# A state-space and attention block: new front, nine drives of the scan on GpSimd, constant rows of the stacks loaded by DMA

**Profiler page.** How to read it: one execution, slowest core, us unless ns; L and a number is a source line. 1 busy time by engine, 2 the same in 40 slices (tenths; PEclk the granted TensorE clock), 3 DMA queues, 4 the chain that set the end, 5 groups by cost and what they waited for, 6 DMA issues and landing times.

```text
span 251.0 us, 4514 instructions; the slowest of 8 cores (242.2 to 251.0 us)
## 1 busy us (share of the span) xinstructions
PE 192.5 (77%) x1387; PEld 95.8 (38%) x1387; DVE 149.9 (60%) x255; ACT 104.3 (42%) x166; POOL 73.1 (29%) x97
## 2 busy tenths in 40 slices
PE   6844997668888787890598996997799887796581
PEld 1311343223333223540344664544455455563131
DVE  1366999999999733300375786845568950441043
ACT  2176598636665005510002465545333337644200
POOL 0652577626898342020012212110200110100000
PEclk9996599999999979997555899999659999999555
DMA  5410000000000000158830000000000001000000
GB/s 108 163 67 0 3 0 0 4 0 0 1 0 1 0 3 0 53 177 154 149 58 1 3 5 4 1 5 4 0 3 2 4 0 25 2 3 14 0 0 10
DMA packets 5471, 6.45 MB, mean 26 GB/s; under 512 B 904, under 2 KB 4744, under 8 KB 5448
## 3 DMA queue, kind: packets, MB, share of 16 engines
q1 hardware_dynamic: 5224, 5.77, 10.0%
q10 hardware_dynamic: 224, 0.39, 0.4%
HBM read 4.54 MB, written 1.62 MB: 25 GB/s over the span
## 4 chain that ended last, share of the span: by engine, by line
PE 36%; DVE 22%; issue 20%; ACT 10%; DMA 7%; POOL 2%; DVEq 1%; SPq 1%; ACTq 0%; POOLq 0%
PE ps L1028 6%; PE ps L1064 6%; DVE ps L704 6%; PE ps L1046 5%; DVE part_max L781 5%; DVE state L712 5%; ACT state L586 4%; DMA k_stack<-qk_dram 3%; DMA xs<-xs_in 2%; PE ps L1119 2%; PE ps L887 2%; PE ps L1098 1%; PE ps L1032 1%; DVE state L866 1%; ACT decay L548 1%
## 5 line engine op out<-in xcount | busy, mean ns | idle before, releaser
L781 DVE TENSOR_REDUCE part_max<-ps 128x4 f32<-128x512 f32 x72 | 47.7, 687 | 29.3 <-PE ps L1032 24.4
L586 ACT ACTIVATE state<-ps 128x1024 f32<-128x1024 f32 x36 | 36.6, 1024 | 31.0 <-PE ps L1046 30.8
L1028 PE MATMUL ps<-k_stack,state 128*128 128x512 bf16 (+3 forms) x104 | 34.6, 371 | 14.8 <-DMA k_stack<-qk_dram 8.4
L427 POOL TENSOR_TENSOR read<-state,c_sb 128x512 f32<-128x512 f32 x28 | 36.0, 1288 | 20.5 <-DVE state L712 19.5
L943 PE MATMUL ps<-read,early 128*128 128x512 f32 x64 | 32.6, 595 | 1.2 <-DVE read L721 1.0
L479 POOL TENSOR_SCALAR_AFFINE_SELECT state<-state 128x1024 f32<-128x1024 f32 x8 | 8.7, 1092 | 66.0 <-ACT state L586 66.0
L925 PE MATMUL ps<-bc_parts,pick 128*128 128x512 bf16 x32 | 13.5, 421 | 14.9 <-DVE state L712 9.0
L1046 PE MATMUL ps<-state,k_stack 128*128 128x128 bf16 x288 | 24.1, 232 | 0.6 <-ACT state L586 0.6
L1064 PE MATMUL ps<-state,v_aug 128*32 128x128 f32 x576 | 22.6, 285 | 2.4 <-ACT state L586 1.9
L548 ACT ACTIVATE decay<-dt,a_neg 128x512 f32<-128x512 f32 x32 | 22.9, 723 | 1.5 <-DVE state L712 1.3
L704 DVE TENSOR_TENSOR ps<-u,ps 128x512 f32<-128x512 f32 x32 | 21.7, 679 | 2.2 <-PE ps L925 2.2
(11 more groups left out here) (153 smaller groups left out, 233.3 us busy)
## 6 DMA issues: line engine op xcount, KB each, us to landing
state<-qk_dram SPq DMA_DIRECT2D x6, 192.0 KB
k_stack<-qk_dram SPq DMA_DIRECT2D x6, 192.0 KB
qk_dram<-relu SPq DMA_DIRECT2D x4, 256.0 KB, 2.4
late<-late_in SPq DMA_DIRECT2D x1, 837.0 KB, 5.4
early<-early_in SPq DMA_DIRECT2D x1, 336.0 KB, 6.2
xs<-xs_in ACTq DMA_DIRECT2D x1, 256.0 KB, 6.3
x_halves<-x_halves_in SPq DMA_DIRECT2D x1, 256.0 KB, 5.6
qk_dram<-bc_rest SPq DMA_DIRECT2D x2, 128.0 KB, 2.3
```

The source lines that it names most:

```text
L427: pool.tensor_tensor(read[:, k % READS, :], state[:, k, :], c_sb[:, k % COPIES, :], ALU.mult)\
L586: act.activation(probs[:, e % PROBS].rearrange("p h q -> p (h q)"), scores, ACT.Exp, scale=SCALE)\
L781: dve.tensor_reduce(part_max[:, first[0], first[1]:first[1] + 4], ps[:, 4 + n % 2, :].rearrange("p (b k) -> p b k", b=4), AX.X, ALU.max)\
L1028: last = pe.matmul(bank[:, at * P:(at + run) * P], q_stack[:, h, block(i)], k_stack[:, h, j * P:(j + run) * P], start=True, stop=not diagonal)
```

**Timings so far.**

| what | value |
|---|---|
| median of 3 runs (lowest to highest) | 251.43 us (250.34 to 253.54) |
| profiled execution, its own time | 252.53 us |
| its span, slowest core (all cores) | 251.0 us (242.2 to 251.0) |
| TensorE / VectorE / ScalarE / GpSimd busy | 77% / 60% / 42% / 29% |
| front, 0 to 22 us: VectorE busy | 8.32 us |
| scans, 32 to 46 us and 46 to 86 us: VectorE busy | 14.00 us and 39.03 us |
| same, GpSimd busy | 10.21 us and 26.61 us |
| same, ScalarE busy | 12.16 us and 20.05 us |
| TensorE granted clock, 22 to 32 / 32 to 86 / 122 to 251 us | 0.58 / 1.00 / 0.82 |

**Computes.**

```python
def _mamba(x, W_in, conv_w, conv_b, W_x, W_dt, b_dt, A_log, D, W_out):   # x: tokens x 64
    xh, z = jnp.split(x @ W_in, 2, axis=-1)                    # 128 and 128 wide
    xh = jax.nn.silu(_causal_conv_k2(xh, conv_w, conv_b))      # two taps and a bias
    x_dbl = xh @ W_x                                           # 4 (dt), 16 (B), 16 (C)
    dt = jax.nn.softplus(dt_low @ W_dt + b_dt)
    # for each of 16 states n and 128 channels, over the tokens t:
    #   h = exp(dt_t * A_n) * h + (dt_t * x_t) * B_t,n ;   y_t = sum_n h * C_t,n
    y = _selective_scan(xh, dt, Bmat, Cmat, -jnp.exp(A_log), D)   # + xh * D
    return (y * jax.nn.silu(z)) @ W_out

x = silu(_group_norm(_mamba(...))) + x
t = t + _L1_attn_ref(_ln_t(t), ...)    # causal attention, 8 heads of 8 over 1024 tokens
t = t + _L1_ffn_ref(_ln_t(t), ...)     # 8 experts, the two likeliest of each token
```

**Patch.** The biases of the convolution and of dt enter PSUM by matmuls of one row of a small new tensor `biases` against a row of constants; the separate additions go. `w_z` comes with the first weights, and the rest of the weights and the second half of the input are asked for once those have landed. VectorE makes the whole split of B and C for the first half. Nine of the 32 drives are made on GpSimd from a ScalarE copy of B, and for those units ScalarE writes the decay to the PSUM bank of B. One read of VectorE moves from unit 15 to unit 21. The stack memsets go; three rows of ones for the key stack come by DMA, and the attention matmuls contract over 72 rows (row maxima) or 75 (scores).

```diff
+BIAS_ROWS = 96
+DVE_READS = (14, 21, 30, 31)
+POOL_DRIVES = (3, 6, 9, 12, 15, 18, 21, 24, 27)
...
-WARM_START = 9
+WARM_START = 6
...
+        b_sb = [parts_home[:, n * BANK:(n + 1) * BANK] for n in range(2)]
+        pool_drive = [soft_e[:, 0:BANK], z_tanh[:, 0:BANK]]
...
+        biases, ones_rows, halves_rows = spare[0:BIAS_ROWS, 0, 0:DI], spare[0:BIAS_ROWS, 1, :], spare[0:BIAS_ROWS, 2, :]
...
             def _(sp):
                 sp.dma_start(early[:, 0:FIRST_W], early_in[:, 0:FIRST_W]).then_inc(first_loaded, 16)
                 sp.dma_start(xs[0:C, half_of(0)], xs_in[0:C, half_of(0)]).then_inc(xs_loaded[0], 16)
+                sp.wait_ge(first_loaded, 16)
                 sp.dma_start(early[:, FIRST_W:], early_in[:, FIRST_W:]).then_inc(early_loaded, 16)
...
+                sp.dma_start(k_stack[KQ:KQ + 3, :, :].rearrange("p h t -> p (h t)").bitcast(F32), ones_in)\
+                  .then_inc(ones_loaded, 16)
...
-                sp.wait_ge(filled, 3 + H)
-                sp.wait_ge(q_zeroed, 1)
...
-                ones_pair = float(np.array([0x3F803F80], np.uint32).view(np.float32)[0])
-                def fill_stack(n):
-                    k_rows = k_stack[:, n, :].bitcast(F32)
-                    pool.memset(k_rows, ones_pair).then_inc(filled, 1)
...
-                low_part(0)
-                pool.wait_ge(bc_ready, 1)
                 for k in range(UNITS):
                     if k == 7:
                         pool.wait_ge(*reads_until(k - 1))
                         low_part(1)
                         pool.wait_ge(bc_ready, 2)
+                    if k + 2 in POOL_DRIVES:
+                        d = POOL_DRIVES.index(k + 2)
+                        pool.wait_ge(b_copied, d + 1)
+                        pool.wait_ge(u_ready, (k + 2) // NS + 1)
+                        if d == 0:
+                            pool.wait_ge(soft_log, 1)
+                        elif d == 1:
+                            pool.wait_ge(z_ready, 1)
+                        else:
+                            pool.wait_ge(scanned, POOL_DRIVES[d - 2] + 1)
+                        pool.tensor_tensor(pool_drive[d % 2], u[:, half_of((k + 2) // NS)], b_sb[d % 2], ALU.mult)\
+                            .then_inc(pool_driven, 1)
...
-                    if NS + 2 <= k < NS + 2 + H:
-                        fill_stack(k - NS - 2)
...
-                pool.memset(q_stack[C:P, :, :].rearrange("p h t -> p (h t)").bitcast(F32), 0.0).then_inc(q_zeroed, 1)
-                pool.wait_ge(q_zeroed, 1)
...
                 act.dma_start(xs[C:P, half_of(0)], xs_in[C:P, half_of(0)]).then_inc(xs_loaded[0], 16)
-                act.dma_start(xs[:, half_of(1)], xs_in[:, half_of(1)]).then_inc(xs_loaded[1], 16)
+                act.dma_start(biases[:, :], biases_in).then_inc(biases_loaded, 16)
                 act.wait_ge(consts_set, 1)
                 act.activation(set_probe[:, :], eps[:, :], ACT.Exp).then_inc(set_loaded, 1)
                 act.wait_ge(first_loaded, 16)
+                act.dma_start(xs[:, half_of(1)], xs_in[:, half_of(1)]).then_inc(xs_loaded[1], 16)
...
-                    act.activation(silu_t[:, half_of(h)], ps[:, h, :], ACT.Tanh, bias=conv_bias[:, :])\
-                       .then_inc(silu_parts, 1)
+                    act.activation(silu_t[:, half_of(h)], ps[:, h, :], ACT.Tanh).then_inc(silu_parts, 1)
...
-                act.wait_ge(conv_w_ready, 2)
                 silu(0)
+                gate_tanh(0)
                 silu(1)
-                gate_tanh(0)
                 load_ln(0)
                 soft_start(0)
                 soft_middle(0)
-                high_part(0)
                 soft_end(0)
-                mid_part(0)
                 between = {2: ((high_part, 1),), 4: ((mid_part, 1),), 6: ((soft_start, 1),), 7: ((soft_middle, 1),),
-                           8: ((soft_end, 1),), 10: ((gate_tanh, 1),)}
+                           8: ((soft_end, 1),), 11: ((gate_tanh, 1),)}
...
+                    if k in POOL_DRIVES:
+                        act.wait_ge(b_copied, POOL_DRIVES.index(k) + 1)
+                        act.activation(ps[:, B_BANKS[k % 3], :], dt[:, half_of(h)], ACT.Exp, scale=a_neg[:, n:n + 1])\
+                           .then_inc(decayed, 1)
+                    else:
+                        act.activation(decay[:, k % DECAYS, :], dt[:, half_of(h)], ACT.Exp, scale=a_neg[:, n:n + 1])\
+                           .then_inc(decayed, 1)
+                    if k + 1 in POOL_DRIVES:
+                        d = POOL_DRIVES.index(k + 1)
+                        act.wait_ge(b_rep, k + 2)
+                        if d >= 2:
+                            act.wait_ge(pool_driven, d - 1)
+                        act.copy(b_sb[d % 2], ps[:, B_BANKS[(k + 1) % 3], :]).then_inc(b_copied, 1)
...
+                dve.memset(halves_rows[:, :], 0.5)
+                dve.memset(ones_rows[:, :], 1.0).then_inc(rows_set, 1)
...
-                dve.tensor_scalar(conv_bias[:, :], w_early("conv_b"), 0.5, None, ALU.mult).then_inc(conv_w_ready, 1)
+                dve.tensor_scalar(w_z[:, :], w_early("w_z"), 0.5, None, ALU.mult).then_inc(conv_w_ready, 1)
                 dve.wait_ge(act_a_exp, 1)
                 dve.tensor_scalar(a_neg[:, :], a_exp[:, :], -1.0, None, ALU.mult).then_inc(vec_ready, 1)
-                dve.wait_ge(early_loaded, 16)
-                dve.tensor_scalar(w_z[:, :], w_early("w_z"), 0.5, None, ALU.mult).then_inc(conv_w_ready, 1)
-                dve.wait_ge(dt_w_ps, 1)
-                dve.tensor_copy(w_dt_full[:, :], ps[:, 6, 0:DI]).then_inc(conv_w_ready, 1)
                 def convolved(h):
                     dve.wait_ge(silu_parts, h + 1)
-                    dve.tensor_scalar(silu_h[:, half_of(h)], ps[:, h, :], conv_bias[:, :], None, ALU.add)\
-                       .then_inc(silu_biased, 1)
-                    dve.wait_ge(silu_biased, h + 1)
-                    dve.scalar_tensor_tensor(xc[:, half_of(h)], silu_t[:, half_of(h)], 1.0, silu_h[:, half_of(h)],
+                    dve.scalar_tensor_tensor(xc[:, half_of(h)], silu_t[:, half_of(h)], 1.0, ps[:, h, :],
                                              ALU.add, ALU.mult).then_inc(xc_ready, 1)
...
-                def soft_relu(h):
-                    dve.wait_ge(soft_abs, h + 1)
-                    dve.tensor_scalar(relu[:, half_of(h)], ps[:, DT_BANKS[h], :], w_early("b_dt"), 0.0, ALU.add, ALU.max)\
-                       .then_inc(relued, 1)
                 def make_dt(h):
                     dve.wait_ge(soft_log, h + 1)
-                    dve.wait_ge(relued, h + 1)
-                    dve.tensor_tensor(dt[:, half_of(h)], relu[:, half_of(h)], soft_a[:, half_of(h)], ALU.add)\
-                       .then_inc(dt_ready, 1)
+                    dve.scalar_tensor_tensor(dt[:, half_of(h)], ps[:, DT_BANKS[h], :], 0.0, soft_a[:, half_of(h)],
+                                             ALU.max, ALU.add).then_inc(dt_ready, 1)
...
+                def bc_parts_of_half_0():
+                    rows, low = slice(2 * GW, P), slice(3 * GW, P)
+                    dve.wait_ge(bc_ps, 1)
+                    dve.tensor_copy(bc_parts[:, half_of(0)], ps[:, BC_BANKS[0], :]).then_inc(bc_high, 1)
+                    dve.wait_ge(bc_high, 1)
+                    dve.tensor_tensor(bc_rest[rows, half_of(0)], ps[rows, BC_BANKS[0], :], bc_parts[rows, half_of(0)],
+                                      ALU.subtract).then_inc(bc_resting, 1)
+                    dve.wait_ge(bc_resting, 1)
+                    dve.tensor_copy(bc_parts[rows, half_of(0)], bc_rest[rows, half_of(0)]).then_inc(bc_mid, 1)
+                    dve.wait_ge(bc_mid, 1)
+                    dve.tensor_tensor(bc_parts[low, half_of(0)], bc_rest[low, half_of(0)], bc_parts[low, half_of(0)],
+                                      ALU.subtract).then_inc(bc_ready, 1)
                 convolved(0)
+                gate_z(0)
+                dve.wait_ge(dt_w_ps, 1)
+                dve.tensor_copy(w_dt_full[:, :], ps[:, 6, 0:DI]).then_inc(conv_w_ready, 1)
+                bc_parts_of_half_0()
                 convolved(1)
-                gate_z(0)
-                soft_relu(0)
-                rest_of_high(0)
                 make_dt(0)
                 make_u(0)
                 def drive_unit(k):
+                    if k in POOL_DRIVES:
+                        return
                     h = k // NS
                     dve.wait_ge(b_rep, k + 1)
                     dve.wait_ge(u_ready, h + 1)
                 def scan_unit(k):
                     dve.wait_ge(decayed, k + 1)
-                    dve.wait_ge(driven, k + 1)
+                    bank = ps[:, B_BANKS[k % 3], :]
+                    if k in POOL_DRIVES:
+                        d = POOL_DRIVES.index(k)
+                        dve.wait_ge(pool_driven, d + 1)
+                        by, drive = bank, pool_drive[d % 2]
+                    else:
```

(102 more changed lines are left out.)

**Outcome.** Change in run time: +11.0%.

The changed kernel takes 279.31 us (median of 5, 278.51 to 280.44) against 251.43 us (5 runs, 249.59 to 253.54): a ratio of 1.110, 95% interval 1.104 to 1.116. It is 11% slower, where 3% faster was forecast. In some executions, whatever the kernel, the cores of one die show a lower clock and the time is some per cent longer; ratios, their intervals and the differences taken from them leave such executions out here, medians given with a range do not.

What follows compares the result with a forecast made beforehand. Three stages, each with its own limit: the front by the last B/C split, the scans by VectorE at 1.77 us a unit, the attention unchanged. 251.4 - 2.8 (front) - 4.6 (scans) = 244.0 us, range 240.0 to 248.5 us.

Steps and rivals of the forecast that it cites:

- Contracting over 72 or 75 rows streams as many columns, so I count zero.: Attention matmuls: fewer contracted rows stream the same number of columns, so the predicted effect on time was zero.
- First drive 2.8 us earlier.: Front: B/C split of the first half on VectorE brings the first drive from 22.02 to 19.2 us.
- I put the first tanh 0.5 us later: Front: three bias matmuls ahead of the convolution, 2.08 us for one of that size, delay the first tanh by 0.5 us.
- 4.6 us off the scan stage.: Scan stage: nine drives (5.2 us) and the second relu (0.6 us) leave VectorE, less 1.2 us of waits.
- stage of some 57 us: Scan stage: predicted length, within which GpSimd's 28 reads and 9 drives take 47.7 us.
- The charge of 1.2 us for GpSimd's lateness: Scan stage: waits charged because three GpSimd reads and a drive take 5.15 us where VectorE needs 4.73 us.
- The memset of the query stack is worth nothing.: After the scans: removing it gains zero, as GpSimd's following root had waited for VectorE's variance until 93.59 us.
- The rival: Scans and front: nine scans held up 0.8 us each, front's gain eaten; about 251 us; within 2% had 0.25.

**Why the prediction was wrong.**

The main cause of the 11% is the contraction over 72 and 75 rows instead of 128. Cut alone in the kernel before, it took the time from 252.9 to 275.9 us (ratio 1.086); put back to 128 in the changed kernel, it took it from 279.3 to 249.1 us.

**"Contracting over 72 or 75 rows streams as many columns, so I count zero."** This step failed. Its first half is right: a score matmul took 216 ns at the shortest and 314 ns at the longest, with 75 rows as with 128. The conclusion is wrong: I put the effect on the clock at nothing, without a reason. With fewer rows the clock granted to TensorE is lower, and matmuls that were not touched take longer too. In the attention the granted clock fell from 0.82 to 0.62, the median score matmul went from 219 to 314 ns, and the untouched value matmuls from a mean of 285 to 381 ns; the stage went from 128.5 to 156.5 us. A lack of work doesn't explain the low clock: in the changed kernel TensorE was busy for all of the 16 us from 192 to 208 us and stayed at the lower level (0.50), where before it was busy for 13.8 of the 16 us from 188 to 204 us and had the upper level throughout (1.00). The Trainium skill, TensorE: Matmul & The Clock Gate, section "What's actually happening", says that the gate follows how busy TensorE has been of late. Read as time without gaps, these traces do not agree with it, by the two stretches just given, and the measurement decides. The same page of the Trainium skill, section "Why this matters for your kernels", says that a single matmul over 32 rows takes the time of one over 128; the equal 216 and 314 ns agree for 75 rows, and it is the reading that I made the whole of my sum.

The cause is the count of rows and not their data: with all 128 rows named in the changed kernel, zero times zero in the unused ones gave 249.2 us and ones against zeros 249.1 us. What the chip counts inside an instruction isn't shown, only what follows from it.

**"First drive 2.8 us earlier."** This step missed too; with this front the first drive came no earlier. The median over the cores was 21.0 us before and 22.1 us in the changed kernel, and 20.5 and 21.6 us in the two kernels with 128 rows, which have the same front. Two things went wrong. The first is the convolution's start. I put the first tanh 0.5 us later; on core 1 it came 2.2 us later (11.76 against 9.53 us). The biases' DMA took until 7.5 us to land, behind the input on the same queue, and three bias matmuls stand in order ahead of the convolution (2.1 us). With the biases asked for first, the convolution was back at 6.8 us, and the median first drive came at 19.3 us: 1.7 us earlier than before, not 2.8 us. The second is TensorE's order. From dt's matmul to the first drive the new front takes 5.4 us instead of 8.5 us, but dt's matmul now follows that of B and C, and it starts 6.7 to 8.0 us behind the convolution instead of 4.8 to 6.3 us (medians over the cores, four profiles of each front). The prediction counted the first and not the second.

**"4.6 us off the scan stage."** Right in kind, too large. From the first drive to the start of the last read VectorE took 63.7 us before and 61.1 us after, 2.6 us less; the "stage of some 57 us" is 32 units of 1.77 us and leaves out what else stands in the stage. The nine drives did leave: two scans in a row take 2.44 us. But the first half had new waits: 1.27 us for a row of B behind the bias matmul and the dt matmul of the second half, 0.8 us for the split of the second half, 0.6 us for a GpSimd drive, and u took 1.76 us instead of 0.66 us. The charge of 1.2 us for GpSimd's lateness was aimed at the wrong engine: VectorE waited for GpSimd 0.8 us in all.

**"The memset of the query stack is worth nothing."** Right: from the start of the group norm's statistics to the root on GpSimd it took 2.8 us before, 3.0 us without the memset, and 3.0 us in the changed kernel with the memset back.

**The rival** that I named (each drive 0.8 us late, and slow bias matmuls that eat the front's gain, 251 us) was not the cause of the result. The front's gain was lost, but by the late load and the order of the matmuls, and the drives were late by 0.8 us in all. No rival spoke of the clock in the attention. The profile before had a hint: the attention's clock was 0.82 there, at the upper level for part of the stage and at the lower for the rest.

Without the rows the change was worth 1.4% on one chip (249.1 us) and, with the biases asked for first, 0.5% on another (248.8 us), where 3% (244.0 us) was forecast. So beside the rows, the front and the scan stage were overestimated together by some 4 us or more.

**What to carry to other kernels.**

Here a matmul over 75 rows was not shorter than one over 128, and with it the matmuls around it took longer (value matmuls 381 instead of 285 ns). So where TensorE sets the pace and its granted clock in the profile is not at the upper level throughout, keep a contraction at 128 rows, with zeros in the unused ones, until a run shows that fewer are harmless. Judge such a change by the clock in windows of the stage and by the median duration of a matmul that was not touched. Both kernels also have expert matmuls over 64 and 96 rows in the attention; whether filling those up would raise the clock above 0.82 was not tried.

When a change brings a small new load ahead of the first matmul, ask for it first: that moved the convolution from 8.6 to 6.8 us.

**What the runs showed of the hardware that was not expected.**

The effect does not add up. In the kernel before, maxima over 72 rows cost 3 to 7 us, scores over 75 rows about 10 us, and both some 22 us, with the granted clock of the attention on the slowest core at 0.78, 0.72 and 0.65 (0.82 with neither). Where one of the two kinds kept its 128 rows, part of the loss stayed away.

Zeros are as good as data: with zero in both operands of the unused rows the clock of the attention was 0.84 on the slowest core, and the time 249.2 us.

On VectorE, u = dt x xc reads both operands from SBUF. For the second half it took 0.66 us before, at 42.84 us, when GpSimd was idle until 43.51 us, and 1.76 us in the changed kernel, while GpSimd made reads. Before:

```profile
42.84 0.66 DVE L677 TENSOR_TENSOR u<-dt,xc 128x512 f32<-128x512 f32 x1
43.51 1.27 POOL L427 TENSOR_TENSOR read<-state,c_sb 128x512 f32<-128x512 f32 x1 [1.20 <-DVE state L712]
```

After:

```profile
42.30 4.17 POOL L439 TENSOR_TENSOR read<-state,c_sb 128x512 f32<-128x512 f32 x3
43.59 1.76 DVE L680 TENSOR_TENSOR u<-dt,xc 128x512 f32<-128x512 f32 x1
```

The drives, which read one operand from PSUM, stayed at 0.67 to 0.70 us. The Trainium skill, GPSIMD Engine Reference, section "Specifications", says that GpSimd shares VectorE's SBUF interfaces and contends with VectorE instructions of two SBUF inputs; these timelines agree.
